# A six-stage attention and MLP kernel: attention with a lag of three quads instead of two, set-up inside the first block, squares added before the mean product

## The chip, the cores and the metric

One core of one Trainium2 chip. The time is the device time of one execution in microseconds (us); of several executions the median is given. TensorE is PE in the profile, VectorE DVE, ScalarE ACT, GpSimd POOL, SyncE SP (here it only issues DMAs).

## What is computed

x is 16 sequences of 128 tokens with 256 features, ctx 16 x 128 x 128, all float32. Four layers follow each other:

```python
# layer 0: RMS norms, rotary self-attention (16 heads of 16) and an MLP, each with two sets of weights chosen by token
h = x + where(vm, attn @ v_dense, attn @ l_dense)            # causal
h = h + sdpa(heads(rms(h) @ cq), ck, cv) @ cdense            # 16 heads of 8, keys and values from ctx
m = rms(h)
h = h + where(vm, silu(m@v_gate)*(m@v_up)@v_down, silu(m@l_gate)*(m@l_up)@l_down)
# layer 1: layer norms, masked attention on ctx (16 heads of 64), gelu MLP 256 -> 1024 -> 256, both gated by tanh
h = h + tanh(attn_gate) * (softmax(mask(q @ k.T)) @ v) @ Wo
h = h + tanh(ff_gate) * gelu(layernorm(h) @ W1) @ W2
# layers 2 and 3: attention on a projected memory, gate, fuse, RMS norm
c = softmax(h @ proj.T / 16) @ proj
h = rms(h + sigmoid([h, c] @ W_gate + b) * c)
```

## The kernel before, in words

The residual x_t stays in SBUF, features on the partitions (two chunks of 128) and the 2048 tokens along the free dimension. Tokens are worked on in 4 groups of 512 (4 sequences). Six stages run one after the other, each a block in which every engine has an instruction stream of its own, tied by semaphores: self-attention (with a set-up block ahead of it), cross-attention, expert MLP, media attention, feed-forward, memory fusion.

**The attention loop** (class Attention) is shared by the first, second and fourth stage. Its unit is a quad: four heads of one sequence, 16 quads in a group, 64 in a stage. A quad goes through: scores on PE (L397), maximum on DVE (L466 with a mask, L472 without), exponential with its sum on ACT (L440), reciprocal of the sums on DVE (L479), multiplication by it on POOL (L450), transposition on PE (L423), copy to SBUF on DVE (L491), product with the values on PE (L411), and a `post` step on DVE that takes the result. The order is written out by hand: in iteration n PE does the scores of quad n, then the value product of quad n - 4, then the transposition of quad n - 2; DVE and POOL take n - 1 for reciprocal and multiplication. Each engine executes strictly in its order. The buffer p has three places (n % 3), pt two or three.

Between these steps stand three slots in each iteration (`between(eng, n, slot)`), in which the stage's other work is placed by hand, by `at` = number of the quad in its group and by slot: the front of the next group (norm, projections, splitting, values) and the back of the group before (output product, addition to x_t). The last group carries the next stage's first norm instead (the `_beyond` functions). Self- and cross-attention split queries and keys in three bf16 parts; SP copies the parts by DMA into stacks (q_stack, k_stack, stack; half of them lie in unused parts of weights_a and weights_b), and at the last slot of a group PE waits for the stacks of the next.

**The norm** (class Norm): ACT squares both feature chunks (L252, L255 for a layer norm after centring), PE multiplies them by a 128 x 128 matrix of 1/256 and sums both chunks in PSUM (L287; a float32 product is two records in the profile, so both chunks are four), ACT makes either a square root (`root`, L264, with the reciprocal on DVE, L299) or a logarithm and an exponential with the factor -0.5 (`inverse_root`, L273 and L275), and DVE scales (L306). In the first two attention stages square stands at quad 0, mean and inverse_root at quad 1, scaling at quad 2. In both MLPs ACT issues square and root together after tile 1, while PE issues the mean product after tile 3. In the fusion eight turns (4 groups, 2 layers) each end in such a norm; ACT loads the table set "natural_log_exp_and_others" ahead of it (L2139).

**The set-up block** (set_up): SP and ACT issue all loads that begin the kernel; DVE and POOL wait for all eight of the signal `loaded` and make the positions, one-hot rows and expert masks step by step (L588 to L663), PE looks up the rotary tables (L677, L678), and DVE takes them, then does the reciprocal and scaling of the first norm. The next block starts with masking the normed x (L895) on DVE and POOL and the projections (L338).

## Time and profile before

| | us |
|---|---|
| median of 3 runs (1345.55 to 1351.27) | 1351.13 |
| the profiled execution | 1352.49 |
| its span, first to last instruction | 1350.9 |
| PE busy, share of the span | 1095.1 (81%) |
| DVE | 685.6 (51%) |
| ACT | 651.9 (48%) |
| POOL | 335.9 (25%) |

The granted TensorE clock is 0.895 of full speed in the mean over the span. By the profile's timeline the set-up takes until about 30 us, the quads of self-attention run from 67 to 322, those of cross-attention from 363 to 541, the expert MLP to 757, the quads of media attention from 796 to 1085, the feed-forward to 1220 and the fusion to the end. Busy times overlap between engines; an engine's idle time matters only where the others wait for it.

### The profile page before, as it was taken

The page shows a single profiled execution, that of the slowest core. Times are in us where ns is not written, and L with a number is a line of the kernel's source. Part 1 is how long each engine was busy: PE and PEld are TensorE (multiplying, and loading weights), DVE is VectorE, ACT ScalarE, POOL GpSimd, SP SyncE. Part 2 cuts the span into 40 slices and gives each one's busy share as a digit, 9 for nine tenths or more (in the row PEclk, how much of TensorE's full clock was granted, in tenths as well). Part 3 has the DMA queues.
Part 4 walks back from the last instruction along what each step waited for, and adds up shares of the span by engine and source line. Part 5 has one row for each costly group of instructions (what it writes and reads, how often), then busy time and mean ns, then how long its engine had stood idle before and what let it go on. Part 6 is the DMA issues. An engine that isn't in the chain of part 4 may idle for free. (4 is left out here: it accounts for less than half of the span.)

```text
span 1350.9 us, 18639 instructions
## 1 busy us (share of the span) xinstructions
PE 1095.1 (81%) x5840; PEld 688.3 (51%) x5840; DVE 685.6 (51%) x2047; ACT 651.9 (48%) x2069; POOL 335.9 (25%) x280
## 2 busy tenths in 40 slices
PE   1667878877278878698899889899998879896996
PEld 0335454543144444586688445444445546685663
DVE  5347474755176676454353235545546614442554
ACT  1155555454277775533332345634536435543775
POOL 3032323224143333810100103231313330002210
PEclk7978887889578776898999989999999988997998
DMA  5203030201521010200000200000000000001001
GB/s 184 93 1 94 1 94 2 87 8 32 159 56 46 11 47 1 94 1 0 0 0 0 71 8 1 9 1 9 1 1 1 1 19 1 0 0 50 1 16 47
DMA packets 32600, 42.28 MB, mean 31 GB/s; under 512 B 2560, under 2 KB 27776, under 8 KB 32256
## 3 DMA queue, kind: packets, MB, share of 16 engines
q1 hardware_dynamic: 31664, 40.38, 9.5%
q10 hardware_dynamic: 848, 0.83, 0.3%
q8 instruction: 43, 0.70, 0.2%
q14 instruction: 45, 0.37, 0.1%
HBM read 20.23 MB, written 2.10 MB: 17 GB/s over the span
## 5 line engine op out<-in xcount | busy, mean ns | idle before, releaser
L450 POOL TENSOR_TENSOR p<-p,recip 128x512 f32<-128x512 f32 x192 | 203.0, 1058 | 553.4 <-DVE recip L479 553.4
L440 ACT ACTIVATE p<-masked,nmax 128x128 f32<-128x128 f32 x512 | 198.7, 390 | 218.2 <-DVE nmax L466 206.3
L491 DVE COPY pt<-pair 128x512 f32<-128x512 f32 x192 | 131.4, 684 | 175.6 <-PE pair L423 174.7
L423 PE MATMUL pair<-ident,p 128*128 128x128 f32 x768 | 138.5, 308 | 49.7 <-POOL p L450 49.4
L423 PEld LDWEIGHTS pair<-ident,p 128*128 128x128 f32 x768 | 93.9, 154 | 111.3 <-POOL p L450 70.6
L345 PE MATMUL pair<-xe,w_part 128*128 128x512 f32 x480 | 121.5, 406 | 15.3 <-DVE hid L1250 14.6
L345 PE MATMUL pair<-hid_part,w_part 128*128 128x512 f32 x456 | 118.0, 399 | 10.9 <-DVE hid_part L1748 9.9
L440 ACT ACTIVATE p<-pair,nmax 128x128 f32<-128x128 f32 x256 | 90.8, 375 | 63.5 <-DVE nmax L472 60.1
L345 PEld LDWEIGHTS pair<-xe,w_part 128*128 128x128 f32 x480 | 94.3, 197 | 38.2 <-DVE hid L1250 17.1
L345 PEld LDWEIGHTS pair<-hid_part,w_part 128*128 128x128 f32 x456 | 87.9, 194 | 31.8 <-ACT hid_part L1719 9.5
L411 PE MATMUL pair<-pt,val 128*32 128x128 f32 (+1 forms) x1536 | 96.2, 303 | 2.5 <-DVE pt L491 2.5
L440 ACT ACTIVATION_READ_ACCUMULATOR p<-masked,nmax 128x1 f32 x512 | 95.9, 187 | 0.0
L287 PE MATMUL pair<-norm_sq,mean_w 128*128 128x512 f32 x96 | 65.0, 815 | 32.5 <-ACT norm_sq L252 26.9
L345 PE MATMUL pair<-xn_part,w_part 128*128 128x512 f32 x240 | 68.1, 429 | 11.5 <-ACT w_part L1708 6.0
L411 PEld LDWEIGHTS pair<-pt,val 128*32 128x32 f32 (+1 forms) x1536 | 48.7, 122 | 55.2 <-issue 44.2
L466 DVE CUSTOM_DVE_ANT_0 masked<-pair,bias_row 128x128 f32<-128x128 f32 x256 | 58.8, 286 | 31.0 <-PE pair L397 30.8
L338 PE MATMUL pair<-xe,weights_a 128*128 128x512 f32 x128 | 62.1, 634 | 14.5 <-POOL xe L895 10.4
L338 PE MATMUL pair<-norm_xn,weights_b 128*128 128x512 f32 x144 | 68.8, 616 | 4.3 <-DVE x_t L1556 2.9
L466 DVE CUSTOM_DVE_ANT_0 masked<-pair,causal 128x128 f32<-128x128 f32 x256 | 58.5, 285 | 25.7 <-PE pair L397 25.7
L1250 DVE TENSOR_TENSOR hid<-norm_sq,pair 128x512 f32<-128x512 f32 x44 | 30.2, 686 | 75.8 <-ACT norm_sq L1231 75.8
L2108 POOL TENSOR_TENSOR x_part<-x_t,x_part 128x1024 fp32r<-128x1024 f32 x8 | 18.8, 2354 | 175.5 <-ACT x_part L2021 175.5
L345 PEld LDWEIGHTS pair<-xn_part,w_part 128*128 128x128 f32 x240 | 48.9, 205 | 26.4 <-issue 15.9
(198 smaller groups left out, 1799.0 us busy)
## 6 DMA issues: line engine op xcount, KB each, us to landing
weights_b<-parts SPq DMA_DIRECT2D x36, 128.0 KB
stack<-parts SPq DMA_DIRECT2D x36, 128.0 KB
q_stack<-parts SPq DMA_DIRECT2D x24, 128.0 KB
k_stack<-parts SPq DMA_DIRECT2D x24, 128.0 KB
weights_a<-parts SPq DMA_DIRECT2D x24, 128.0 KB
context<-in_ctx SPq DMA_DIRECT2D x8, 256.0 KB, 3.5
weights_a<-in_w SPq DMA_DIRECT2D x2, 1024.0 KB, 7.1
out_x<-x_t SPq DMA_DIRECT2D x4, 512.0 KB, 3.1
```

The source lines that it names most:

```text
L287: mm = eng.matmul(self.square_bank, mean_w[:], self.sq[:, c, :], start=c == 0, stop=c == FC - 1)
L338: mm = eng.matmul(to, w, x, start=n == 0, stop=n == len(factors) - 1)
L345: mm = eng.matmul(to, w, x, start=start and n == 0, stop=stop and n == len(passes) - 1)
L411: mm = eng.matmul(self.place(bank[4 + u % 2], k, h), self.value(g, b, q, h), self.pt[:, k % self.depth, h, :], start=self.first(q), stop=True,
L423: mm = eng.transpose(t_pair[:, m % 2, h * SEQ:(h + 1) * SEQ], self.p[:, m % 3, h, :], ident[:])
L440: e = eng.activation(self.p[:, n % 3, h, :], src, ACT.Exp, bias=self.nmax[:, n % 2, h:h + 1], scale=scale, accum_out=self.sums[:, n % 3, h ...
L450: eng.tensor_tensor(self.p[:, m % 3], self.p[:, m % 3], self.recip[:, m % 3].unsqueeze(2).to_broadcast([P, QUAD, SEQ]), ALU.mult)\
L466: eng.tensor_tensor_reduce(out=self.masked[:, n % 2, h, :], in0=s_pair[:, n % 2, h * SEQ:(h + 1) * SEQ], in1=self.mask(g, b), scale=-1.0, ...
L491: eng.tensor_copy(self.pt[:, m % self.depth].rearrange("p h k -> p (h k)"), t_pair[:, m % 2, :]).then_inc(s["pt_ready"].sem, 1)
L1250: eng.tensor_tensor(hid[:, t % 2], act[:, t % 2], banks(t)[:, 1, :], ALU.mult)\
L2108: eng.tensor_tensor(x_parts[1][:], x(u), x_parts[0][:].bitcast(F32), ALU.subtract)\
```

## The change

- The lag: constants TURN = 3 and VALUE = 5 take the place of 2 and 4, for the transposition and the value product. p, sums and recip get four places. pt keeps its depth. Loops run five iterations beyond the last quad instead of four.
- The set-up block is gone. Its steps stand inside the self-attention block, each waiting for its own load; temporary data lie in buffers of the attention that are not used yet. The norm and the masking (both parts on DVE) come ahead of the rotary tables, which PE looks up after its first two projections. POOL's mask work comes after DVE's. The first norm uses inverse_root.
- The norm: DVE adds the squares of the two chunks in place (`summed`), and PE takes one product of the sum. The norm ahead of media attention keeps two products (`added=False`).
- Places: in self- and cross-attention summed stands at quad 1, mean and inverse_root at quad 2, scaling at quad 3; the self-attention back part, POOL's masking and some copies of values move by one or two quads. In the expert MLP ACT's root moves from tile 1 to 3, DVE's part from 3 to 4, the steps that use it by one. In the feed-forward root moves from 1 to 4, DVE's part from 4 to 6. In the fusion summed stands behind the division.
- The table set with logarithm and exponential is loaded explicitly at the start of the self-attention and the media attention block.

```diff
+TURN, VALUE = 3, 5
...
-            for c in range(FC):
-                mm = eng.matmul(self.square_bank, mean_w[:], self.sq[:, c, :], start=c == 0, stop=c == FC - 1)
-            mm.then_inc(self.mean_ready.sem, 1)
+            there = self.sum_ready if self.added else self.sq_ready
+            eng.wait_ge(there.sem, there.upto(g, 1))
+            chunks = 1 if self.added else FC
+            for c in range(chunks):
+                mm = eng.matmul(self.square_bank, mean_w[:], self.sq[:, c, :], start=c == 0, stop=c == chunks - 1)
+            mm.then_inc(self.mean_ready.sem, 1)
+
+        def summed(self, eng, g):
+            eng.wait_ge(self.sq_ready.sem, self.sq_ready.upto(g, 1))
+            eng.tensor_tensor(self.sq[:, 0, :], self.sq[:, 0, :], self.sq[:, 1, :], ALU.add).then_inc(self.sum_ready.sem, 1)
...
-            self.p = sb("p", [P, 3, QUAD, SEQ], F32, own)
-            self.depth = 2 + together
+            self.p = sb("p", [P, TURN + 1, QUAD, SEQ], F32, own)
+            self.depth = VALUE - TURN + together
...
-            for n in range(self.quads + 4):
+            for n in range(self.quads + VALUE):
...
-                m = n - 4
+                m = n - VALUE
...
-                m = n - 2
+                m = n - TURN
...
-                    if n >= 3:
-                        self.wait(eng, "turned_ready", n - 2)
+                    if n > TURN:
+                        self.wait(eng, "turned_ready", n - TURN)
...
                 if i == 0 and g:
+                    for out_of in (s["v_out_a"], s["v_out_d"]):
+                        eng.wait_ge(out_of.sem, out_of.upto(g - 1, GROUP // 2))
...
-                if slot == 0:
-                    if at == 1:
-                        mean(eng, g)
-                    elif 6 <= at < 10:
+                if (at, slot) == (2, 0):
+                    mean(eng, g)
+                elif slot == 0:
+                    if 6 <= at < 10:
...
-                if at == 4 and slot > 0:
+                if at == 5 and slot > 0:
                     output(eng, g, slot - 1)
...
-                if (at, slot) == (2, 2):
+                if (at, slot) == (1, 1):
+                    norm.summed(eng, g)
+                elif (at, slot) == (3, 0):
...
-                if (at, slot) == (3, 1):
+                if (at, slot) == (5, 0):
                     take_values(eng, g, 3)
...
-                if at in (4, 5) and slot == 2:
-                    add(eng, g, at - 4)
+                if at in (5, 6) and slot == 2:
+                    add(eng, g, at - 5)
...
-                if at in (3, 4) and slot == 0 and g:
+                if at in (4, 5) and slot == 0 and g:
...
                 @block.sync
                 def _(eng):
+                    eng.dma_start(tt_first, a["tt"][0:GT].partition_broadcast(P)).then_inc(s["tt_in"].sem, 16)
+                    eng.dma_start(consts, a["consts"]).then_inc(s["consts_in"].sem, 16)
+                    eng.dma_start(pos_i, a["pos"].partition_broadcast(P)).then_inc(s["consts_in"].sem, 16)
+                    load_weights(eng, 0)
+                    eng.dma_start(ident[:], a["ident"]).then_inc(s["ident_in"].sem, 16)
+                    eng.dma_start(tt_rest, a["tt"][GT:].partition_broadcast(P)).then_inc(s["tt_rest_in"].sem, 16)
+                    eng.dma_start(x_t[:, :, GT:], a["x"][:, :, GT:]).then_inc(s["x_rest"].sem, 16)
+                    load_weights(eng, 1)
...
                 @block.scalar
                 def _(eng):
+                    eng.dma_start(x_t[:, :, 0:GT], a["x"][:, :, 0:GT]).then_inc(s["x_first"].sem, 16)
+                    eng.dma_start(raw_gates[:], a["gates"].partition_broadcast(P)).then_inc(s["gates_in"].sem, 16)
+                    eng.dma_start(scales[:], a["scales"]).then_inc(s["scales_in"].sem, 16)
...
+                    came(eng, "gates_in")
+                    eng.activation(gates[:], raw_gates[:], ACT.Tanh).then_inc(s["setup_a"].sem, 1)
+                    eng.preload_act_table_set("natural_log_exp_and_others")
+                    came(eng, "x_first")
+                    norm.square(eng, 0)
+                    eng.wait_ge(s["setup_p"].sem, s["setup_p"].upto(0, 3))
+                    norm.inverse_root(eng, 0)
...
                 @block.vector
                 def _(eng):
+                    step = chain(eng, s["setup_d"])
+                    came(eng, "tt_in")
+                    experts(eng, step, is_one, tt_first, 0, GROUP)
+                    norm.summed(eng, 0)
+                    came(eng, "scales_in")
+                    norm.scaled(eng, 0)
+                    norm.there(eng, 0)
                     masked(eng, 0, 0)
+                    masked(eng, 0, 1)
+                    rope_angles(eng, step)
+                    take_rope(eng, step)
                     first_front(eng, dve_front, start=AFTER_NORM)
...
                 @block.tensor
                 def _(eng):
+                    eng.wait_ge(s["setup_p"].sem, s["setup_p"].upto(0, 3))
+                    norm.tensor(eng, 0)
                     weights_there(eng, 0)
-                    first_front(eng, pe_front, start=AFTER_NORM)
+                    for at in range(AFTER_NORM, 6 + 2):
+                        pe_front(eng, 0, at, 0)
+                    rope_looked_up(eng)
+                    came(eng, "ident_in")
+                    first_front(eng, pe_front, start=6 + 2)
...
                                 norm.square(eng, g + 1)
+                            if t == 3 and more:
                                 norm.root(eng, g + 1)
-                            if t == 4 and more:
+                            if t == 5 and more:
                                 normed_high(eng, g + 1)
...
+                            if t == 1 and more:
+                                norm.summed(eng, g + 1)
-                            if t == 3 and more:
+                            if t == 4 and more:
                                 norm.vector(eng, g + 1)
...
                             if t == 1 and more:
                                 norm.square(eng, g + 1)
+                            if t == 4 and more:
                                 norm.root(eng, g + 1)
...
+                            if t == 3 and more:
+                                norm.summed(eng, g + 1)
-                            if t == 4 and more:
+                            if t == 6 and more:
                                 norm.vector(eng, g + 1)
```

## Rows read from the trace of the kernel before

**Rows 1.** Busy time by stage; columns: stretch, length, each engine's busy us, granted clock, DMA.

```profile
67.00:322.00 255.00, 198.01 (x1275) 114.76 (x1277) 160.38 (x746) 136.91 (x558) 81.59 (x70) 0.86 0.13 38
...
363.00:541.00 178.00, 145.56 (x1095) 79.53 (x1092) 113.54 (x242) 123.15 (x548) 67.19 (x64) 0.75 0.12 31
...
796.00:1085.00 289.00, 258.75 (x1596) 143.87 (x1593) 154.91 (x722) 142.62 (x568) 83.53 (x82) 0.98 0.01 3
```

**Rows 2.** Timeline of the set-up (start, us, engine, line, operation, [idle <-releaser]), then one issue.

```profile
7.66 2.32 SPq L209 DMA_DIRECT2D weights_a<-in_l_dense  x1
...
13.44 0.23 DVE L659 CAST pos_f<-pos_i 128x128 f32<-128x128 int32 x1 [13.44 <-DMA keys<-in_keys]
...
33.43 15.55 PE L338 MATMUL pair<-xe,weights_a 128*128 128x512 f32 x32 [9.80 <-POOL xe L895]
...
weights_a<-in_l_dense SPq DMA_DIRECT2D x1, 256.0 KB, 10.2
```

**Rows 3.** Waits of PE, self-attention then cross-attention; us in total, times, longest.

```profile
PE pair L423 <- POOL p L450: 25.7, 24, 2.6
PE pair L287 <- ACT norm_sq L252: 8.3, 4, 3.0
...
PE pair L397 <- DMA weights_b<-parts: 3.7, 2, 2.6
...
PE pair L423 <- POOL p L450: 18.8, 21, 2.4
PE pair L287 <- ACT norm_sq L252: 5.6, 3, 2.9
```

**Rows 4.** Groups of instructions: count | busy us, mean ns | idle before.

```profile
L273 ACT ACT_TABLE_LOAD x13 | 16.7, 1283 | 0.2
...
L2071 DVE TENSOR_TENSOR fused<-fused,x_t 128x512 f32<-128x512 f32 x16 | 11.1, 692 | 0.6
...
L2028 ACT ACTIVATE norm_rstd<-norm_dev 128x512 f32<-128x512 f32 x8 | 5.0, 630 | 0.3
```

**Rows 5.** Timeline of one normalisation in cross-attention, PE, ACT, DVE, POOL.

```profile
451.81 3.75 PE L287 MATMUL pair<-norm_sq,mean_w 128*128 128x512 f32 x4 [1.31 <-ACT norm_sq L252]
...
456.30 1.28 ACT L275 ACT_TABLE_LOAD   x1
...
458.33 2.20 DVE L306 SCALAR_TENSOR_TENSOR norm_xn<-x_t,scales,norm_rstd 128x512 f32<-128x512 f32 x2
...
458.38 1.60 POOL L450 TENSOR_TENSOR p<-p,recip 128x512 f32<-128x512 f32 x1 [5.90 <-DVE recip L479]
```

**Rows 6.** Busy time of quads alone, late in self-attention and in cross-attention.

```profile
290.00:318.00 28.00, 21.96 (x195) 13.03 (x196) 20.79 (x127) 18.19 (x91) 11.46 (x11) 0.95 0.00 1
525.00:533.00 8.00, 8.00 (x61) 4.55 (x61) 5.06 (x12) 5.92 (x32) 4.13 (x4) 0.50 0.01 2
```

**Rows 7.** Expert MLP: PE's waits, then timeline of ACT and PE around one.

```profile
PE pair L345 <- DVE hid L1250: 14.6, 3, 4.9
...
617.40 1.28 ACT L264 ACT_TABLE_LOAD   x1 [6.92 <-PE pair L287]
...
622.16 5.31 PE L345 MATMUL pair<-xe,w_part 128*128 128x512 f32 x12 [4.86 <-DVE hid L1250]
...
628.67 2.88 PE L345 MATMUL pair<-xe,w_part 128*128 128x512 f32 x12
```

**Rows 8.** Feed-forward: PE's waits, then timeline of PE.

```profile
PE pair L345 <- DVE hid_part L1748: 9.9, 4, 2.8
...
1150.57 1.62 PE L345 MATMUL pair<-hid_part,w_part 128*128 128x512 f32 x6 [2.77 <-DVE hid_part L1748]
```

**Rows 9.** Fusion: timeline of PE and ACT in one turn, then the chain's last product.

```profile
1291.60 1.88 PE L287 MATMUL pair<-norm_sq,mean_w 128*128 128x512 f32 x4
...
1293.52 0.69 ACT L2026 ACTIVATE norm_dev<-pair,eps_cols 128x512 f32<-128x512 f32 x1 [0.21 <-PE pair L287]
...
1341.01 3.42 PE pair L287 x4
```

More of the change, by code:

```diff
@@ L427, in scalar @@
         def scalar(self, eng, between):
-            for n in range(self.quads + 4):
+            for n in range(self.quads + VALUE):
                 if n < self.quads:
-                    if n >= 3:
-                        self.wait(eng, "turned_ready", n - 2)
+                    if n > TURN:
+                        self.wait(eng, "turned_ready", n - TURN)
                     for h in range(QUAD):
@@ L455, in vector @@
         def vector(self, eng, between):
-            for n in range(self.quads + 4):
+            for n in range(self.quads + VALUE):
                 if n < self.quads:
@@ L476, in vector @@
                     self.wait(eng, "p_ready", m + 1)
[L477 to L479 removed]
+                    if m > TURN:
+                        self.wait(eng, "norm_ready", m - TURN)
+                    eng.reciprocal(self.recip[:, m % (TURN + 1)], self.sums[:, m % (TURN + 1)]).then_inc(s["recip_ready"].sem, 1)
                 between(eng, n, 0)
[L481 removed]
+                m = n - VALUE
                 if m >= 0 and (m + 1) % self.unit == 0:
@@ L684, in self_attention, with chain, step @@
+    def chain(eng, done):
+        count = [done.start]
+        def step(ins):
+            count[0] += 1
+            ins.then_inc(done.sem, 1)
+            eng.wait_ge(done.sem, count[0])
+        return step
     def self_attention():
@@ L687, in self_attention @@
             rope = sb("rope", [P, 2, 2, SEQ], F32, own)
-            set_up(norm, rope)
             xe = sb("xe", [P, 2, FC, GT], F32, own)
@@ L705, in self_attention @@
             s["stacked"].block(4 * SLOTS, amount=16)
-            s["setup_p"].block(1, 1)
+            s["setup_d"].block(11, 1)
+            s["setup_p"].block(8, 1)
+            s["setup_a"].block(1, 1)
+            for n in ("tt_in", "tt_rest_in", "consts_in", "ident_in", "scales_in", "gates_in", "masks_in", "x_first", "x_rest"):
+                s[n].block(2 if n in ("consts_in", "masks_in") else 1, 1, 16)
+            s["rope_ready"].block(1, 1)
             def post(eng, u):
@@ L1743, in body @@
                                 norm.centre(eng, g + 1)
-                            if t == 4 and more:
+                            if t == 3 and more:
+                                norm.summed(eng, g + 1)
+                            if t == 6 and more:
                                 norm.vector(eng, g + 1)
@@ L2159, in _ @@
                             divided(eng, u + 1)
+                        norm.summed(eng, u)
+                        if more:
                             take_turned(eng, u + 1)
```

193 lines of the change are left out of this document (81 added, 112 removed).

## Prediction

> **What bounds the kernel now.** I read the busy time by stage first [rows 1]. TensorE (PE) is the busiest engine in each attention stage (198 of 255 us, 146 of 178, 259 of 289), no other comes near it, so a gap of PE is worth time and work taken from PE is too. The same rows show the granted clock: 0.98 in media attention, 0.86 in self-attention, 0.75 in cross-attention. The levels are 1.0 (2.4 GHz) and 0.5 (1.2 GHz), so at least 2 x 0.14 x 255 = 71 us of self-attention and 2 x 0.25 x 178 = 89 us of cross-attention ran at the lower one. Next the waits of PE: in both stages the largest is the transposition waiting for GpSimd's (POOL's) multiplication, 25.7 + 18.8 us, then the mean product waiting for ScalarE's (ACT's) squares, 8.3 + 5.6 us [rows 3]. The timeline of one normalisation shows how they hang together [rows 5]: PE waits 1.31 us for the squares, spends 3.75 us on four records of the mean at half clock, ACT changes its function table behind it, and POOL has had nothing to do for 5.90 us. A lag of two quads cannot bridge that.
>
> The profiled execution took 1352.5 us (span 1350.9); the runs' median is 1351.1, 1.4 below. I make the sum against 1352.5 and leave the difference, which is smaller than any term. About 0.5% (7 us) is what a measurement of this kernel can tell from no change.
>
> **Set-up.** Before, VectorE (DVE) starts at 13.44, when the last of all loads is there, and PE's first projection starts at 33.43 [rows 2]: 20 us of small steps, the reciprocal, masks and a block's end. Afterwards the norm hangs on x and the scales alone; the projection still needs the six weights, of which the last was issued at 7.66 and took 10.2 us, so 17.9 [rows 2]; it now goes behind fewer bytes. I take a start at 19, the norm's own chain ending about there too: 14 us less. But the rotary tables now come after the norm: PE looks them up between the second projection and the third, DVE scales them twice, and the third waits for two rotations. Four DVE instructions at 0.69 [rows 4] and the look-up itself: 3.5 us back. POOL's mask work starts only behind DVE's, beside the projections; the moved loads (types of the rest, x of the rest) stand behind the first weights on SP's queue and ahead of the first stacks, which cannot be issued before the projections are through. **-11 us** (6 to 14).
>
> **One product for the mean.** Two of four records go from each of 24 products; media's four stay. At half clock that is 3.75 / 2 = 1.88 us [rows 5], at full 1.88 / 2 = 0.94 [rows 9]. Eight of the 24 run inside the quads of self- and cross-attention, where the row shows half clock; one in media; three each in the expert MLP and feed-forward; eight in the fusion; one in the set-up (in its term). 8 x 1.88 + 0.94 = 16; some of them will run at the full clock: **-14 us** (9 to 16). For it DVE adds the squares, 0.69 us each by the addition of that size [rows 4]. In the quads it is put one quad ahead of PE's product, so it is hidden as long as DVE is less than full (160 of 255 us, 114 of 178 [rows 1]); its cost if not is 9 x 0.69 = 6 us. Behind it on DVE stand the back part and the copy of the transposed quad, on which PE waits a quad later.
>
> **The add beside POOL.** DVE and POOL disturb each other in this kernel: two scaled multiplications that both read the on-chip memory took 2.20 us, and the POOL multiplication under them 1.60 [rows 5], where POOL's 64 of that stage average 67.19 / 64 = 1.05 [rows 1]. The Trainium skill (SBUF — State Buffer, Who interferes with whom) has a rule that speaks against this change: a DVE instruction with two SBUF inputs contends with a GpSimd instruction that reads SBUF; the new add is one. By that rule alone the nine adds among quads would each meet a POOL multiplication. The trace's stretched pair agrees with it. In the sum I leave it out, as three quads of lag cover it; it is a rival below.
>
> **Squares and their order.** The mean is moved from one quad behind the squares to two (self and cross), so the waits of 8.3 + 5.6 = 13.9 [rows 3] go nearly wholly: **-10 us** (4 to 14); what is late next is ACT's logarithm, now in the same quad as the mean.
>
> **The lag of three.** The transposition waits for the multiplication of the quad before last but one. Ends: all 44.5 us of POOL waits [rows 3], or 10. Where quads run alone late in self-attention, PE works 22.0 of 28 us and DVE 20.8 [rows 6], so a fifth at most is to be had there; and PE waits at a group's end for the stacks by DMA (3.7 us on one pair [rows 3]), which start at quad 13 as before: part of what is won turns into that wait. I take somewhat over half: **-26 us**. The extra iteration at each stage's end holds no work, and the drain there is a chain of the same instructions: 0.
>
> **Function tables.** Not in the change's name: the set with both logarithm and exponential is loaded once ahead of the self and media quads. Before, the logarithm and the exponential of each of 13 norms load a table each, 13 + 13 of 1283 ns [rows 4], 33 us of ACT. In the fusion, where that set is loaded beforehand, the exponential follows with 0.3 us idle over eight [rows 4]. Of self and cross this is in the waits above already (POOL starved); for media's five norms it is 12.8 us of ACT, mostly beside PE: **-4 us** (0 to 10).
>
> **Clock.** With the gaps at each group's start gone, some of the 160 us at half clock returns; a us of dense work at half clock costs half a us. Against it: eight quads' worth of cross-attention had PE busy 8.00 of 8 us and still 0.50 [rows 6], so lack of gaps alone does not bring it back. **-5 us** (+5 to -40).
>
> **Expert MLP.** ACT asks for the root right behind the squares and stands 6.92 us until PE reaches the mean [rows 7]; the next tile's activation is behind it, so PE then waits 4.86 us for DVE, three times (14.6), and runs the next twelve records in 5.31 instead of 2.88 us at a fallen clock. Putting the root two tiles later frees all three: 14.6 + 3 x 2.43 + 3 x 0.94 = 24.7. The reciprocal and scaling on DVE also move a tile later and may hold up one: **-22 us** (14 to 25).
>
> **Feed-forward.** The same at 2.77 us [rows 8], 9.9 us in four waits. 3 x 2.77 + 3 x 0.94 = 11; but the norm's DVE part moves from tile 4 to tile 6 of 8, next to the group's end, and can delay the last parts by about 1 us each: **-8 us** (0 to 13).
>
> **Fusion.** The mean shrinks by 0.94, but ACT's logarithm stands idle only 0.21 us for it [rows 9]: its table load ends hardly earlier, and ACT sets the turn. 7 x 0.21 = 1.5. In the last turn the chain itself has the product, 3.42 us [rows 9]: 1.71 less, 0.69 more. **-2.5 us** (0 to 7).
>
> Sum: 11 + 14 + 10 + 26 + 4 + 5 + 22 + 8 + 2.5 = 102.5; 1352.5 - 102.5 = **1250 us**.
>
> **Rivals.** (a) *The waits in the quads only change their name.* The stacks by DMA, DVE with one more instruction and ACT's exponentials hold the pace; the lag, the squares and the tables then bring nothing (26 + 10 + 4 = 40). For it: the DMA waits and the busy DVE; against: DVE idles over a third. 1290 us, 0.17. (b) *The clock comes back with the gaps*: half of the 160 us turn to the full clock, 160 / 2 / 2 = 40 us less work time, 35 beyond my 5. 1215 us, 0.15. (c) *POOL and the add block each other*: per pair 2.20 - 1.38 = 0.8 on DVE and 0.6 on POOL; nine times 1.4 = 12 us. 1262 us, 0.10. That is what the skill's SBUF rule (above) would do here. (d) *Slower: the clock falls in media attention.* The lag spreads work more thinly and the clock falls as in cross-attention: 259 x 0.98 / 0.75 = 338 us, 80 more, and self-attention from 0.86 to 0.75 198 x 0.86 / 0.75 = 227, 29 more: 1250 + 109 = 1359 us. It decides if media's clock falls below about 0.77. Against: nothing is taken from the quads there but gaps. 0.03. (e) Smaller mishaps together that leave it within 0.5%: 0.03.
>
> **How the numbers follow.** The forecast has 0.52 and stands at 1250. Its own terms with their ends, not all bad at once, give 1225 to 1285; the range goes on to (b) below and (a) with a bad set-up above: 1208 to 1303. Faster by over 0.5%: all but (d) and (e), 0.94.
>
> **What would show it.** First projection near 19 instead of 33.4 us, first quad some 11 us sooner; no table load at the logarithm in the attention stages; the mean with two records; POOL waits of PE under 20 us together; no wait of PE in the MLP near 4.9; fusion turns shorter by about 0.2. Wrong: POOL waits gone while cross-attention stays near 178 us, or half clock for longer than before.

## The result and the profile after

| | us |
|---|---|
| changed kernel, median of 4 runs (1294.57 to 1314.09) | 1303.14 |
| before, median of 4 runs beside them | 1348.34 |
| ratio, with its 95% interval | 0.9652 (0.9623 to 0.9681) |
| the profiled execution, its span | 1314.09, 1312.3 |

Faster, by 45 us, where 102.5 were forecast, and 1303.14 lies just outside the range. Two further series of the same changed kernel (again, after2) gave medians of 1312.3 (6 runs, ratio 0.9732, 0.9703 to 0.9761) and 1310.04 (4 runs, beside 1345.96 of before). Medians hold all runs, ratios leave out those that lie over 1.5% above the fastest of their series, counted as slow: here 1314.09, the profiled one, further on 1311.57 of selfplaces and 1316.58 and 1318.49 of after2. The changed kernel's runs scatter from 1294.57 to 1318.49, with the mean granted clock: the four above had 0.895, 0.900, 0.919 and 0.921 at 1314, 1310, 1296 and 1295 us. So versions of different series that lie less than about 10 us apart can't be told apart by their medians, and I read stages as well.

For that I cut each profile at the starts of marked instructions: the first exponential of each attention stage, the first hidden part of both MLPs, the first fused result. A stretch so holds a stage's quads and the front of the next stage.

| us (granted clock) | before | after | gain | forecast | after2 |
|---|---|---|---|---|---|
| set-up, to the first exponential | 67.6 | 56.8 | 10.8 | 11 | 59.4 |
| self-attention | 296.2 (0.84) | 292.4 (0.86) | 3.8 | 55, with the next | 295.6 (0.83) |
| cross-attention | 187.2 (0.74) | 189.6 (0.66) | -2.4 | | 180.9 (0.74) |
| expert MLP | 245.5 (0.97) | 226.4 (0.98) | 19.1 | 22 | 224.2 (0.99) |
| media attention | 309.7 (0.97) | 305.6 (0.97) | 4.1 | 4 | 305.0 (0.98) |
| feed-forward | 141.5 (0.90) | 140.9 (0.90) | 0.6 | 8 | 136.0 (0.94) |
| fusion | 103.1 (0.97) | 100.6 (0.96) | 2.5 | 2.5 | 100.6 (0.95) |

The gains add up to 38.5, and the two profiled executions lie 1352.5 - 1314.1 = 38.4 apart. 53.6 of the 64 us that are missing were forecast for the two stages whose quads and norms the lag and the places change.

The last column is the same kernel once more, profiled at 1303.49 us. There the two attention stages together gain 6.9 us instead of 1.4, still far from 55, and the feed-forward 5.5 instead of 0.6. The profile of again (1317.22 us) is like the first, but for self-attention at 296.4. For again I had expected that a faster execution differs in the two attention stages alone, by 10 us or more; between again and after2 these differ by 9.4, but the feed-forward by 4.9 and the MLP by 2.2 as well.

The set-up, in the timeline of PE of the changed kernel (start, us, engine, line, operation, [idle <-releaser]):

```profile
12.55 2.04 PE L295 MATMUL pair<-norm_sq,mean_w 128*128 128x512 f32 x2 [12.55 <-DVE norm_sq L301]
20.11 8.72 PE L351 MATMUL pair<-xe,weights_a 128*128 128x512 f32 x16 [5.52 <-DVE xe L837]
...
31.74 7.11 PE L351 MATMUL pair<-xe,weights_a 128*128 128x512 f32 x16 [2.46 <-DVE rot_s L744]
```

The first projection starts at 20.11 instead of 33.43 [rows 2], the norm's chain being last as I had put it, and the look-up costs a gap of 2.46 us before the third projection.

The busy time by stage of the changed kernel (columns as in [rows 1]), self- and cross-attention:

```profile
56.00:309.00 253.00, 189.17 (x1264) 109.88 (x1261) 162.53 (x750) 125.63 (x550) 87.05 (x70) 0.88 0.13 39
349.00:529.00 180.00, 155.78 (x1082) 83.97 (x1082) 118.74 (x246) 112.89 (x540) 67.93 (x65) 0.65 0.12 31
```

PE lost work in both, yet it is busy longer in cross-attention than before (155.8 against 145.6 [rows 1]), at a clock of 0.65 instead of 0.75.

The waits of PE in self-attention of the changed kernel, 56 to 310 us (us in total, times, longest):

```profile
PE pair L424 <- DVE pt L504: 10.9, 13, 2.3
PE pair L295 <- ACT val L769: 10.7, 4, 3.2
PE pair L351 <- ACT val L769: 10.5, 3, 3.5
PE pair L351 <- issue: 9.3, 3, 3.1
PE pair L410 <- DMA k_stack<-parts: 6.6, 1, 6.6
PE pair L351 <- DVE rot_s L744: 6.4, 6, 1.3
```

and in cross-attention, 349 to 529 us:

```profile
PE pair L410 <- ACT p L453: 12.3, 11, 2.2
PE pair L351 <- DVE norm_xn L319: 4.4, 3, 1.9
PE pair L295 <- DVE norm_sq L301: 2.5, 3, 1.4
```

The waits for POOL's multiplication, 25.7 and 18.8 us [rows 3], are gone, as the lag was to do. In their place stand waits that were small or not there: the value product for DVE's copy (0.4 us before), the mean and the other products (L351) for ACT's copies of values (5.5 before, none of it at the mean), and in cross-attention the scores for ACT's exponential, which was 1.7 us before. The mean still waits, now 10.7 us instead of 8.3 in self-attention; behind what it waits has changed.

The sum shows it best. The length of the two stages of the table less PE's busy time in them is PE's idle time: 120.4 us before (483.4 less 363.0), and 117.9, 116.6 and 121.4 in the three profiles of the changed kernel. 44.5 us of waits went by name, and PE's idle time stayed what it was.

The expert MLP, waits of PE of the changed kernel, 529 to 728 us:

```profile
PE pair L358 <- ACT w_part L1248: 5.4, 1, 5.4
PE pair L358 <- DVE hid L1275: 2.2, 1, 2.2
```

The three waits of 4.9 us [rows 7] are gone. In the feed-forward they are not. Its waits, 1046 to 1185 us:

```profile
PE pair L358 <- DVE hid_part L1782: 10.4, 3, 3.5
PE pair L358 <- ACT w_part L1739: 6.0, 1, 6.0
```

and its timeline around one, DVE and PE:

```profile
1117.62 3.35 DVE L312 RECIPROCAL norm_rstd<-norm_dev 128x512 f32<-128x512 f32 x1
1121.00 1.42 DVE L319 SCALAR_TENSOR_TENSOR norm_xn<-norm_xn,scales,norm_rstd 128x512 f32<-128x512 f32 x2
1122.33 0.88 DVE L325 TENSOR_SCALAR norm_xn<-norm_xn,scales 128x512 f32<-128x512 f32 x2
1123.12 1.29 DVE L1782 TENSOR_TENSOR hid_part<-hid,hid_part 128x512 fp32r<-128x512 f32 x2
...
1123.95 4.61 PE L358 MATMUL pair<-hid_part,w_part 128*128 128x512 f32 x10 [3.47 <-DVE hid_part L1782]
```

DVE's part of the norm is one block of 5.6 us, three in all, and PE stands behind each. Before, four waits took 9.9 us [rows 8]; now three take 10.4, in all three profiles. PE idles 21 us of this stage in after and in after2 alike; the 4.9 us between the two are PE's busy time (119.9 and 115.2 us) at the clock of 0.90 and 0.94.

The fusion ends with the halved product, in the chain of work that ended last:

```profile
1303.18 0.70 DVE norm_sq L301
...
1303.93 2.09 PE pair L295 x2
```

3.42 became 2.09 + 0.70, which is 0.6 less where 1.0 was forecast, and the table loads at the logarithm of the attention stages are gone.

### The profile page after: what moved, and what is told of

It is laid out like the page before. It is cut to its first block and busy times, and to the rows that moved or that the text cites. A ratio compares the mean times of both kernels' runs of the same rounds, so it can differ in the third digit from the quotient of the medians.

```text
span 1312.3 us, 18537 instructions
## 1 busy us (share of the span) xinstructions
PE 1075.6 (82%) x5792; PEld 678.9 (52%) x5792; DVE 700.2 (53%) x2071; ACT 618.4 (47%) x2044; POOL 340.0 (26%) x279
## 5 line engine op out<-in xcount | busy, mean ns | idle before, releaser
L463 POOL TENSOR_TENSOR p<-p,recip 128x512 f32<-128x512 f32 x192 | 209.0, 1089 | 534.1 <-DVE recip L492 534.1
L436 PE MATMUL pair<-ident,p 128*128 128x128 f32 x768 | 143.3, 320 | 1.2 <-POOL p L463 0.4
L358 PE MATMUL pair<-hid_part,w_part 128*128 128x512 f32 x456 | 121.3, 407 | 11.3 <-DVE hid_part L1782 10.4
L436 PEld LDWEIGHTS pair<-ident,p 128*128 128x128 f32 x768 | 98.3, 160 | 58.7 <-issue 48.0
L358 PE MATMUL pair<-xe,w_part 128*128 128x512 f32 x480 | 117.9, 396 | 3.4 <-DVE hid L1275 2.2
L424 PE MATMUL pair<-pt,val 128*32 128x128 f32 (+1 forms) x1536 | 101.1, 317 | 13.3 <-DVE pt L504 13.2
L358 PEld LDWEIGHTS pair<-xe,w_part 128*128 128x128 f32 x480 | 91.0, 190 | 24.8 <-DVE hid L1275 3.1
L424 PEld LDWEIGHTS pair<-pt,val 128*32 128x32 f32 (+1 forms) x1536 | 50.4, 126 | 71.2 <-issue 48.5
L351 PE MATMUL pair<-norm_xn,weights_b 128*128 128x512 f32 x144 | 71.9, 639 | 8.5 <-DVE norm_xn L319 4.4
L351 PE MATMUL pair<-xe,weights_a 128*128 128x512 f32 x128 | 61.3, 626 | 19.4 <-DVE rot_s L744 6.2
L295 PE MATMUL pair<-norm_sq,mean_w 128*128 128x512 f32 x56 | 39.2, 803 | 35.3 <-DVE norm_sq L301 21.2
L2142 POOL TENSOR_TENSOR x_part<-x_t,x_part 128x1024 fp32r<-128x1024 f32 x8 | 18.8, 2354 | 173.0 <-ACT x_part L2055 173.0
L1534 PE MATMUL pair<-q,weights_b 128*128 128x512 f32 x128 | 57.8, 598 | 0.8 <-DVE q L1481 0.8
```

What stands on the lines that cost most here:

```text
L295: mm = eng.matmul(self.square_bank, mean_w[:], self.sq[:, c, :], start=c == 0, stop=c == chunks - 1)
L351: mm = eng.matmul(to, w, x, start=n == 0, stop=n == len(factors) - 1)
L358: mm = eng.matmul(to, w, x, start=start and n == 0, stop=stop and n == len(passes) - 1)
L424: mm = eng.matmul(self.place(bank[4 + u % 2], k, h), self.value(g, b, q, h), self.pt[:, k % self.depth, h, :], start=self.first(q), stop=True,
L436: mm = eng.transpose(t_pair[:, m % 2, h * SEQ:(h + 1) * SEQ], self.p[:, m % (TURN + 1), h, :], ident[:])
L463: eng.tensor_tensor(self.p[:, m % (TURN + 1)], self.p[:, m % (TURN + 1)], self.recip[:, m % (TURN + 1)].unsqueeze(2).to_broadcast([P, QUAD ...
```

## The experiments

Unless another base is named, each is one edit of the changed kernel, and the stage figures are cut as in the table above. Times are medians, with the ratio to the kernel before and its interval.

**The lag alone** (lag2).

```diff
-TURN, VALUE = 3, 5
+TURN, VALUE = 2, 4
```

> The changed kernel with the lags put back to 2 and 4 (two constants), all else as changed. Theory A (the waits only changed their name, the lag gives nothing): as the changed kernel within 5 us, 1295 to 1305. Theory B (my forecast, the lag was worth 26 us and another step failed): 1320 us or more, with the waits of PE for POOL's multiplication back at 40 us in self- and cross-attention. Theory C (the lag costs clock in cross-attention, whose granted clock was 0.65 in the changed kernel and 0.75 before): 1285 to 1292 us, with cross-attention's clock at 0.72 or more.

1316.89 us, 0.9774 (0.9760 to 0.9788), beside 1312.3 of the changed kernel in the same series. The waits of PE in self-attention:

```profile
PE pair L436 <- POOL p L463: 23.7, 23, 2.3
PE pair L351 <- issue: 10.7, 4, 3.7
PE pair L295 <- ACT val L769: 7.6, 4, 3.2
```

In cross-attention, 349 to 529 us:

```profile
PE pair L436 <- POOL p L463: 20.6, 29, 2.4
PE pair L410 <- ACT p L453: 2.6, 3, 1.9
```

44.3 us of POOL waits are back, and the kernel is 5 us slower. Its two attention stages take 484.3 us together, those of the changed kernel 482.0, 485.9 and 476.5. That is the centre of the miss: the waits that are taken away uncover others of nearly their size. The lag costs cross-attention no clock that these runs can tell from scatter (0.76 here, 0.66, 0.66 and 0.74 in the changed kernel).

**Two products everywhere, no addition** (twoprod).

```diff
-        def __init__(self, scale, bias=None, src=None, banks=(6, 7), ahead=False, tight=False, groups=GROUPS, added=True):
+        def __init__(self, scale, bias=None, src=None, banks=(6, 7), ahead=False, tight=False, groups=GROUPS, added=False):
...
         def summed(self, eng, g):
+            if not self.added:
+                return
```

> The changed kernel with two mean products per norm and no addition on DVE in any stage; places and lag as changed. If the products lie on PE's path as I forecast (14 us in the quads, 5 in the MLPs, 2.5 in the fusion less the addition): 12 to 20 us slower than the changed kernel, 1307 to 1320. If in the quads other waits cover them: 3 to 8 us slower, all of it in the MLPs and the fusion.

1312.41 us, 0.9736 (0.9710 to 0.9761), against 1312.3: no difference, less than either theory. By stages the fusion takes 103.3 instead of 100.6 us, so there the halved product is worth 2.7; elsewhere product and addition together bring nothing clear: self-attention takes 301.2 us (292.4 to 296.4 in three profiles of the changed kernel), which is longer, but cross-attention 181.4 (180.9 to 189.6) and the MLP 223.1 (224.2 to 226.4); and combined2, below, finds no gain of the additions in self-attention.

**Without the table sets loaded ahead** (notables), and **the kernel before with them** (b_tables).

```diff
-                    eng.preload_act_table_set("natural_log_exp_and_others")
                     came(eng, "x_first")
...
-                    eng.preload_act_table_set("natural_log_exp_and_others")
                     first_front(eng, act_front)
```

> The changed kernel without the two explicit loads of the table set, so that logarithm and exponential load a table each in 13 norms (26 loads of 1.28 us, 33 us of ACT). If ACT's pause stands on the path in the quads: 15 to 30 us slower than the changed kernel. If lag and slack cover it: within 5 us.

> The kernel before with the table set of logarithm and exponential loaded once ahead of the quads of self- and media attention, nothing else. With a lag of two quads ACT's pause of 2.6 us at each of 13 norms should show more than in the changed kernel, where its removal was worth about 5 us. If it is on the path: 10 to 25 us faster than before. If PE's mean and the half clock hide it: under 5 us.

notables 1316.83 us, 0.9778 (0.9762 to 0.9793), 4.5 above its neighbour; media attention 309.1 instead of 305.6. b_tables 1341.05 beside 1346.42, 0.9959 (0.9946 to 0.9973). The groups of notables (count | busy, mean ns | idle) show what comes back, 28 table loads:

```profile
L279 ACT ACT_TABLE_LOAD x14 | 18.0, 1283 | 3.3 <-PE pair L295 3.1
L281 ACT ACT_TABLE_LOAD x14 | 18.0, 1283 | 0.2
```

36 us of ACT (33 in the kernel before, which has 26 such loads) are worth 4.5 to 5.4 us of time: most of it lay beside other work.

**The MLP's places in the kernel before** (b_mlp): root behind tile 3, scaling and splitting one tile later.

```diff
                                 norm.square(eng, g + 1)
+                            if t == 3 and more:
                                 norm.root(eng, g + 1)
-                            if t == 4 and more:
+                            if t == 5 and more:
                                 normed_high(eng, g + 1)
...
-                            if t == 3 and more:
+                            if t == 4 and more:
                                 norm.vector(eng, g + 1)
-                            if t == 5 and more:
+                            if t == 6 and more:
```

> The kernel before with one thing of the change alone: in the expert MLP the root moves from tile 1 to 3 and what follows it on DVE and ACT by one tile; still two mean products. If PE's three waits of 4.9 us and the clock that fell behind them were the whole of that stage's gain: 17 to 22 us faster than before, the stage (with media's front) 226 to 229 instead of 245.5 us. If the gain came from the halved product: under 5 us.

1324.58 us, 0.9822 (0.9803 to 0.9841), beside 1346.98. The stage falls from 245.5 to 224.2 us, all that the changed kernel gains there, with two products still. Its waits of PE:

```profile
PE pair L345 <- ACT w_part L1223: 5.4, 1, 5.4
PE pair L287 <- ACT norm_sq L255: 2.5, 1, 2.5
```

**One stage's additions** (crossprod): the two norms that fall into cross-attention and MLP go back to two products.

```diff
-    cross_norm = Norm(W_LN_CROSS, ahead=True)
-    mlp_norm = Norm(W_LN_MLP, ahead=True, tight=True)
+    cross_norm = Norm(W_LN_CROSS, ahead=True, added=False)
+    mlp_norm = Norm(W_LN_MLP, ahead=True, tight=True, added=False)
```

> The changed kernel, with two mean products again for the norms ahead of cross-attention and of the expert MLP alone, so in the group starts of cross-attention, where PE then has 1.7 us more work each. Theory A (a denser PE keeps the higher clock, the work taken away is given back by it): cross-attention's clock goes from 0.66 to 0.72 or more and its stage from 189.5 to 181 to 185 us; the whole 3 to 8 us faster than the changed kernel in the same call. Theory B (the difference seen without any addition was chance): clock and stage as in the changed kernel, whole within 3 us or slower.

(The early return of `summed` from twoprod belongs to it.) 1297.81 us, 0.9642 (0.9620 to 0.9665); cross-attention 172.6 us at 0.83. Its five runs (1294.80 to 1304.29) lie in the lower half of what the changed kernel's runs span, so I split it further.

**The product twice, additions kept** (crossdouble), and **two products and an addition that nobody reads** (crossidle).

```diff
-            for c in range(chunks):
-                mm = eng.matmul(self.square_bank, mean_w[:], self.sq[:, c, :], start=c == 0, stop=c == chunks - 1)
+            for c in range(2 if self.twice else chunks):
+                mm = eng.matmul(self.square_bank, mean_w[:], self.sq[:, 0 if self.twice else c, :],
+                                start=c == 0 or self.twice, stop=c == chunks - 1 or self.twice)
```

and crossidle, beside the edit of crossprod:

```diff
+            if not self.added and not idle:
+                return
-            eng.tensor_tensor(self.sq[:, 0, :], self.sq[:, 0, :], self.sq[:, 1, :], ALU.add).then_inc(self.sum_ready.sem, 1)
+            eng.tensor_tensor(self.sq[:, 0, :] if self.added else idle[-1][:], self.sq[:, 0, :], self.sq[:, 1, :], ALU.add).then_inc(self.sum_ready.sem, 1)
```

> The changed kernel with all of DVE's additions, but PE takes the product of the sum twice over in the norms ahead of cross-attention and of the expert MLP (the second overwrites the first with the same values). It parts the two explanations of what two products brought in cross-attention (172.6 us at clock 0.83 instead of 189.5 at 0.66). Theory A (PE's denser work keeps the clock): cross-attention 172 to 181 us, clock 0.74 or more. Theory B (DVE's addition was the harm, 0.7 to 1.3 us of a full engine, and waits behind it): 188 to 192 us, clock below 0.70, the whole no faster than the changed kernel or 2 to 4 us slower.

> The changed kernel, but in the norms after the cross-attention's and MLP's side of it TensorE takes two products and waits for no addition, while VectorE still makes every addition, into a buffer that nobody reads. Against crossdouble (1308.0 us; same products, but they wait for the addition) and crossprod (1297.8; same products, no addition). If it is VectorE's time and its place in VectorE's order that cost (an addition waits there for ScalarE's squares, with copies of the groups queued behind it), this stays near crossdouble, 1303 to 1310 us, with the stretch from the first exp of the cross-attention to the first hidden part at 180 to 190 us. If it is TensorE's wait on the addition, it comes to crossprod, 1295 to 1300 us, with that stretch at 172 to 178 us.

crossdouble 1307.99 us, 0.9723 (0.9708 to 0.9738), cross-attention 180.3 at 0.81; crossidle 1302.38, 0.9682 (0.9655 to 0.9710), 176.3 at 0.81. Doubling the product cost nothing that shows against the changed kernel (ratios 0.9652 and 0.9732). That holds against the term of 14 us. Neither run parts its theories: the stage of crossdouble falls to theory A, its median to theory B, and crossidle lies between by its median and on PE's side by its stage; both profiles are of the fastest run of their series. How much of the difference between 1298 and 1308 is DVE's time and how much PE's wait is left open. That it is more than scatter isn't shown: combined and combined2, below, have crossprod's edit too, and their cross-attention takes 177.9 us (0.78) and 180.7 (0.76), as that of after2 with its additions (180.9).

**The places in self-attention** (selfplaces): ACT's and DVE's copies of values a quad or a slot earlier.

```diff
-                if (at, slot) == (5, 0):
+                if (at, slot) == (4, 1):
                     take_values(eng, g, 3)
...
-                if (at, slot) == (1, 0):
+                if (at, slot) == (0, 0):
```

> The changed kernel with two copies of values in self-attention put back: DVE's from the slot just ahead of the output product (quad 5) to quad 4, ACT's from quad 1 to quad 0. If these places made the new waits of PE there (3 x 3.1 us ahead of the output product, 3 x 3.2 us ahead of the mean): self-attention 10 to 18 us shorter (296 to 280), the whole 1 per cent faster than the changed kernel. If DVE is simply full there: within 3 us, the waits under other names.

1294.34 us, 0.9594 (0.9553 to 0.9635); self-attention 288.8 against 292.4 to 296.4 in three profiles of the changed kernel. Its waits of PE:

```profile
PE pair L295 <- DVE norm_sq L301: 10.6, 4, 2.7
PE pair L351 <- ACT val L769: 10.5, 3, 3.5
PE pair L424 <- DVE pt L504: 8.6, 12, 1.8
```

The 9.3 us of "issue" are gone (5.6 us for DVE's `mixed` came) and the stage is 4 to 8 us shorter, where 10 to 18 were expected. The mean's 10.7 us only changed its releaser. In the changed kernel, in the group at 195 us, DVE's addition ended at 195.86, ACT's copy of values, which empties the bank that the mean writes, at 196.98, and the mean began at 197.03. Here the copy stands ahead of the squares; the addition runs from 195.31 to 196.82, 1.51 us beside a multiplication of POOL, and the mean begins at 196.97.

**The feed-forward's block of DVE split** (ffsplit): root one tile sooner, reciprocal and scaling in two tiles.

```diff
-                            if t == 4 and more:
+                            if t == 3 and more:
                                 norm.root(eng, g + 1)
...
-                            if t == 6 and more:
-                                norm.vector(eng, g + 1)
+                            if t == 4 and more:
+                                norm.reciprocal(eng, g + 1)
+                            if t == 5 and more:
+                                norm.scaled(eng, g + 1)
+                                norm.biased(eng, g + 1)
```

> The changed kernel with the feed-forward's root at tile 3, the reciprocal at tile 4 and scaling with bias at tile 5, instead of root at 4 and all of DVE's part at 6. If DVE's 5.6 us in one piece next to the group's end make PE's wait of 3.5 us in each of three groups, and the clock that falls behind it: the feed-forward stage 130 to 135 instead of 140.9 us. If ACT's table loads are the cause: within 2 us.

1297.50 us, 0.9607 (0.9566 to 0.9648). The stage takes 122.9 us at 0.94 instead of 140.9 at 0.90 or 136.0 at 0.94 (after2), less than expected. PE's idle time in it falls from 20.9 to 10.5 us, by just the three waits; the rest, 7.6 and 2.9 us, is PE's busy time. Its waits of PE have no DVE among the long ones any more:

```profile
PE pair L358 <- ACT w_part L1739: 6.0, 1, 6.0
PE pair L1916 <- PEq L1712: 1.8, 1, 1.8
```

**Together** (combined: crossprod, selfplaces, ffsplit), **the same with the lag of two** (combined_lag2), **and without additions in self-attention** (combined2).

> The changed kernel with all three amendments: two products for the norms of cross-attention and expert MLP, values copied earlier in self-attention, the feed-forward's norm split over tiles 3 to 5. If they act in stages of their own and add: 17 + 18 + 6 us off the changed kernel's 1302 to 1317, so 1265 to 1280. If what the clock gives in one stage is chance: 1280 to 1295.

> The combined kernel with the lags at 2 and 4. Theory A (the lag gives little because other waits hold the pace): within 6 us of the combined kernel. Theory B (the lag was worth its 26 us and the fallen clock hid it; at a higher clock it shows): 15 us or more slower, most of it in cross-attention.

> The version put together from the crossprod, selfplaces and ffsplit edits, and now the additions are gone from the self-attention too (TensorE takes two products for every mean but the fusion's). If VectorE's additions cost time in the self-attention as they did in the cross-attention (crossprod 1297.8 against 1303.1 to 1312.3), the whole is 1270 to 1277 us against the 1279.1 of the version with additions in the self-attention. If the additions there lie in idle time of VectorE, 1277 to 1283 us: no difference, or up to 2 us more for the second product.

1279.08 us, 0.9507 (0.9491 to 0.9523); 1281.23, 0.9516 (0.9503 to 0.9529); 1279.25, 0.9501 (0.9479 to 0.9523). These three are the best: 5% below the kernel before, and by the ratios some 18 to 31 us below the changed one; their slowest run (1283.09) lies 11 us below its fastest (1294.57). The lag of three brings 2 us, less than the intervals tell apart, though the POOL waits are back in combined_lag2, from 56 to 310 and from 349 to 529 us:

```profile
PE pair L438 <- POOL p L465: 29.9, 27, 2.3
...
PE pair L438 <- POOL p L465: 18.6, 23, 2.4
```

Those 48.5 us of waits cost 2. The three gains, expected at 17, 18 and 6 us, did not add up in full: cross-attention takes 177.9 us in combined, not the 172.6 of crossprod. The additions in self-attention bring nothing by the median; the stage is 284.0 us without them and 288.5 with them.

**What holds cross-attention now** (halfmax): the maximum over half of the keys, so half the maximum is left out, beside the changed kernel once more (after2).

```diff
-                        eng.tensor_reduce(self.nmax[:, n % 2, :], s_pair[:, n % 2, :].rearrange("p (h k) -> p h k", h=QUAD),
+                        eng.tensor_reduce(self.nmax[:, n % 2, :], s_pair[:, n % 2, :].rearrange("p (h k) -> p h k", h=QUAD)[:, :, 0:SEQ // 2],
```

> The changed kernel, but in the cross-attention VectorE takes each head's maximum over the first 64 keys instead of all 128 (it leaves half the maximum out; the rest is as it was). That takes 0.3 of 0.68 us from 64 instructions, some 20 of VectorE's 119 us in that stretch. If VectorE or the way scores, maximum, exponential sets the pace of the cross-attention, the stretch from its first exp to the first hidden part falls from 189 to 170 to 178 us. If TensorE at half clock sets it (155.8 us busy of 180 at 0.65), it stays at 183 to 190 us, or the shorter waits of TensorE come back as a lower clock.

> The changed kernel as it is, on the same chip as the run beside it, so that both are compared with it. Expected 1295 to 1317 us, as in its earlier runs; the stretch from the first exp of the cross-attention to the first hidden part at 189 us.

1294.86 us (1292.47 to 1297.81), 0.9627 (0.9610 to 0.9644), beside 1310.04 (1296.04 to 1318.49). Cross-attention takes 167.0 us; in after2 180.9, in the two other profiles of the changed kernel 189.6 and 189.5. The waits of PE from 349 to 529 us, halfmax:

```profile
PE pair L410 <- DMA stack<-parts: 22.3, 1, 22.3
PE pair L410 <- ACT p L453: 14.0, 18, 1.9
```

and after2:

```profile
PE pair L410 <- DMA stack<-parts: 21.1, 1, 21.1
PE pair L410 <- ACT p L453: 16.4, 19, 2.2
```

(The long DMA wait is the start of the stage; it was 23.0 before.) Busy time and clock over the whole stage (columns as in [rows 1]), halfmax, then after2:

```profile
351.91:518.93 167.02, 134.14 (x1099) 74.64 (x1100) 105.86 (x248) 121.08 (x551) 77.03 (x71) 0.82 0.17 52
...
354.94:535.84 180.90, 147.54 (x1099) 82.00 (x1100) 123.29 (x248) 122.79 (x551) 77.76 (x71) 0.74 0.16 48
```

The stage is 13.9 us shorter, more than either theory said, but the waits aren't: PE idles 32.9 and 33.4 us. 13.4 of the 13.9 us are PE's busy time, at a clock of 0.82 instead of 0.74. Against stages with nearly that clock halfmax is 5.6 us (crossprod, 172.6 at 0.83) to 13 us shorter (crossidle 176.3 and crossdouble 180.3 at 0.81). So these runs put no figure on DVE's maximum. Whether the shorter maximum raised the clock or the clock was high by chance is open: halfmax's four runs have a mean clock of 0.911 to 0.919, those of the changed kernel 0.889 to 0.921, and the two faster runs of after2, 1303.49 and 1296.04, lie in the mean only 5 us above halfmax.

That the scores of quad n + 2 wait for the exponential of quad n is in the order of the kernel: in cross-attention the scores have two places (s_pair, n % 2), each free when its exponential is done. The lag lengthens the way behind the exponential and leaves this one as it was. It is what PE waits for most once the POOL waits are gone (12.3 to 16.4 us against 1.7); no run gives the scores a third place, so what that would bring isn't shown.

## Why the prediction was wrong

- **Set-up, right:** 10.8 of 11 (8.2 in after2), start 20.1 against 19, look-up in the place named. The fusion (2.5 of 2.5) and the tables (4 forecast; media 4.1, whole 4.5 to 5.4) too.
- **Expert MLP, right, 3 us too high:** 19.1 in the profile, 21.3 in b_mlp by the places alone. The 3 x 0.94 for the product, which I had added, aren't there.
- **"The lag of three", -26 us: this step failed.** I took over half of PE's 44.5 us of waits for POOL as time. All 44.5 went, and the lag is worth 2 to 5 us (lag2, combined_lag2). The error is a rule of reckoning: a wait's length is an upper bound of its worth. What is late next was named for this term, the stacks by DMA (ACT's exponentials and DVE only in rival (a)), but it was others: DVE's copy, ACT's copies of values and ACT's exponential. They were in the trace of before, in other lines: the exponential at 1.7 us in cross-attention, the value copies at 5.5 in self-attention. A small wait there didn't mean slack; the POOL wait, which stands in the same loop of PE, had covered it (this is argued from PE's order, the renamed waits are shown).
- **"Squares and their order", -10 us: failed alike.** The mean's wait is 10.7 us in self-attention (8.3 before) and 2.5 to 3.5 in cross-attention (5.6 before). I took the squares for all that the mean waits for. It also waits for ACT's copy of values, which the change moved one quad later, and for the new addition. One quad more between squares and mean was spent by these two.
- **"One product for the mean", -14 us: failed.** Half the records did go, but twoprod, crossdouble and combined2 find no gain outside the fusion that stands out of the scatter. In these stages PE waits for other engines, and its work had no full price; I had said that a gap and a piece of work are both worth time, and both were reckoned at full.
- **"Feed-forward", -8 us: failed.** The forecast put the delay by DVE's block at "about 1 us each"; it was 3.5. The block is 3.35 + 1.42 + 0.88 = 5.6 us and stands at tile 6, next to the group's end. The longest of them, the reciprocal, was not in my rows, and I chose a number without it. ffsplit confirms the place: without the waits the stage falls by 13 to 18 us, more than my whole term. The 5.5 us that after2 gains here come with the clock; its waits are the same 10.4 us.
- **Clock, -5 us: sign wrong in this profile.** Cross-attention ran at 0.66 against 0.74; in after2 at 0.74, no better than before.
- **The rivals.** (a), the waits only change their name, is what happened; it gave 1290, and with the feed-forward's missing 7.4 and the MLP's 2.9 it gives 1300. Its price left out the product, which fell to nothing by the same mechanism; with its 14 us too it gives 1314, the profiled execution. That the sum meets it so closely is luck: executions of this kernel lie up to 24 us apart. I gave it 0.17. (c), the addition and POOL: in cross-attention an addition that began under a multiplication took 1.34 us instead of 0.69, and POOL's multiplication 1.04, not longer at all. Timeline, DVE and POOL:

```profile
438.81 1.34 DVE L301 TENSOR_TENSOR norm_sq<-norm_sq 128x512 f32<-128x512 f32 x1 [0.33 <-ACT norm_sq L258]
...
438.56 1.04 POOL L463 TENSOR_TENSOR p<-p,recip 128x512 f32<-128x512 f32 x1 [1.13 <-DVE recip L492]
```

In self-attention the addition began first, and POOL paid:

```profile
195.20 0.66 DVE L301 TENSOR_TENSOR norm_sq<-norm_sq 128x512 f32<-128x512 f32 x1
...
195.36 1.40 POOL L463 TENSOR_TENSOR p<-p,recip 128x512 f32<-128x512 f32 x1 [1.13 <-DVE recip L492]
```

So the contention that the Trainium skill names (SBUF — State Buffer, Who interferes with whom) shows here: one of the two is lengthened, in these rows the one that began second, DVE by 0.65 us or POOL by 0.36. Over the eight additions among quads of self- and cross-attention the lengthenings add up to 3.6 us, where I had reckoned 12 for both engines. (b) and (d) didn't come: media kept 0.97 to 0.98.

## What to carry to other kernels

Before a wait of the critical engine is counted as gain, take it out on paper and ask at each of the next steps of that engine what it would then wait for. Look for a ring that is not lengthened (here two places for scores), and put the lag back in a trial: one run prices it. After the change compare PE's idle time in all, not the wait that was aimed at: here it stayed at 117 to 121 us. Halving work on an engine that waits for others brought nothing clear here outside the fusion. Where stages of one kernel differ by the granted clock, split a stage's gain into busy and idle time before a cause is named. When a block of instructions is moved on an in-order engine, add up the whole block by its rows and look for who is served behind it: splitting 5.6 us over two tiles, and moving it forward, brought more here than anything else in the feed-forward.

## What was unexpected of the hardware

- One and the same kernel runs cross-attention at different granted clocks. Three profiles of the changed kernel have 0.66, 0.66 and 0.74, and 189.6, 189.5 and 180.9 us. Over all profiles length goes roughly with the clock: 185.0 us at 0.69 (selfplaces), 180.7 at 0.76 (combined2), 177.9 at 0.78 (combined), 176.3 and 180.3 at 0.81 (crossidle, crossdouble), 172.6 at 0.83 (crossprod), 167.0 at 0.82 (halfmax). The feed-forward varies as well with the same instructions: 140.9 us at 0.90, 139.2 at 0.91 (halfmax), 136.0 at 0.94 (after2), with PE idle 21 us in each. No run here shows what decides between them; the number of products does not, since two of them go with 0.74 (twoprod) and with 0.83.
- The clock of cross-attention fell in two of three profiles of the changed kernel, from 0.74 to 0.66, though PE had half the mean's records there and no POOL wait: in the first it was busy 155.8 of 180 us and the stage won nothing.
- An addition of DVE and a multiplication of POOL that overlap cost either 0.65 us on DVE or 0.36 us on POOL in the rows above, by which of them began first; in selfplaces, where POOL began 0.08 us ahead of DVE, the addition took 1.51 us instead of 0.69.
